# Thirteen instead of ten blocks loaded before the first wait, in a two-layer graph attention kernel

**Trace summary.** One profiled execution on the slowest core, in us unless ns is written; L12 is line 12 of the kernel. 1 busy time (PEld: TensorE's weight loads), 2 busy tenths in 40 slices (PEclk: granted clock), 3 DMA queues, 4 the chain that ended last, 5 costly groups with the idle time before them and its releaser, 6 DMA issues.

```text
span 891.3 us, 24265 instructions; the slowest of 8 cores (884.2 to 891.3 us)
## 1 busy us (share of the span) xinstructions
PE 724.8 (81%) x10782; PEld 675.3 (76%) x10782; DVE 698.6 (78%) x1285; ACT 179.6 (20%) x394; POOL 212.8 (24%) x119
## 2 busy tenths in 40 slices
PE   6977978898888888787888878788887988787993
PEld 2677868797788788686878868787877878687973
DVE  0499758889786886877689696878779797878987
ACT  3678970110010101001020100102020010102035
POOL 0000004333132150603306060431605051250000
PEclk9999999999999999999999999999999999999897
DMA  8989999999999999999999999999999999999900
GB/s 247 345 268 303 338 343 340 325 342 329 343 314 318 345 337 339 321 300 338 336 311 342 324 335 331 333 347 319 341 333 340 327 342 330 337 337 334 333 33 24
DMA packets 44376, 279.11 MB, mean 313 GB/s; under 512 B 5232, under 2 KB 6640, under 8 KB 11760
## 3 DMA queue, kind: packets, MB, share of 16 engines
q1 hardware_dynamic: 43552, 277.43, 92.6%
q10 hardware_dynamic: 720, 0.13, 0.1%
HBM read 277.02 MB, written 0.52 MB: 311 GB/s over the span
## 4 chain that ended last, share of the span: by engine, by line
DVE 35%; PE 27%; DMA 27%; issue 6%; POOL 2%; ACT 2%; SPq 0%; DVEq 0%; ACTq 0%
DMA raw<-adj 26%; PE psum L493 16%; DVE masks L989 15%; PE psum L567 6%; DVE late L1134 4%; POOL late L1324 2%; DVE late L1103 2%; DVE late L1156 2%; PE psum L412 2%; DVE y L1021 1%; DVE stats L1001 1%; DMA own<-xT 1%; DVE late L1083 1%; DVE rows L994 1%; PE psum L430 1%
## 5 line engine op out<-in xcount | busy, mean ns | idle before, releaser
L493 PE MATMUL psum<-rows,masks 128*128 128x129 f16 (+1 forms) x8192 | 531.5, 224 | 136.1 <-DVE masks L989 123.9
L493 PEld LDWEIGHTS psum<-rows,masks 128*128 128x128 bf16 x8192 | 499.6, 100 | 157.0 <-DVE masks L989 151.0
L989 DVE TENSOR_SCALAR masks<-raw,wg 128x2048 bf16<-128x2048 int32 (+1 forms) x250 | 336.3, 1356 | 79.6 <-DMA raw<-adj 69.8
L1324 POOL TENSOR_TENSOR late<-own,late 128x512 bf16<-128x512 fp8e4 x112 | 212.1, 1908 | 581.2 <-DVE late L1134 581.2
L567 PE MATMUL psum<-late 128*128 128x129 f16 x1792 | 120.7, 221 | 8.9 <-POOL late L1324 8.9
L567 PEld LDWEIGHTS psum<-late 128*128 128x128 bf16 x1792 | 109.3, 98 | 10.1 <-POOL late L1324 10.0
L1134 DVE SCALAR_TENSOR_TENSOR late<-es_bc,neg_ed,own 128x512 bf16<-128x512 f32 x112 | 107.8, 972 | 7.2 <-PE psum L567 5.9
L722 ACT ACTIVATE staged<-psum 128x258 f32<-128x258 f32 (+1 forms) x30 | 11.3, 384 | 449.4 <-PE psum L493 449.4
L1156 DVE SCALAR_TENSOR_TENSOR late<-late,factors,psum 128x387 f32<-128x387 f32 (+1 forms) x112 | 46.4, 475 | 43.1 <-PE psum L567 43.0
L710 ACT ACTIVATE own<-masks 128x2048 fp8e4<-128x2048 bf16 x32 | 59.9, 1899 | 4.7 <-DVE masks L989 4.7
L1103 DVE SCALAR_TENSOR_TENSOR late<-h,weights,late 128x128 f16<-128x128 f32 x128 | 36.9, 352 | 0.6
(11 more groups left out here) (139 smaller groups left out, 364.7 us busy)
## 6 DMA issues: line engine op xcount, KB each, us to landing
raw<-adj SPq DMA_DIRECT2D x242, 1024.0 KB, 10.4
late<-adj SPq DMA_DIRECT2D x10, 1024.0 KB, 13.0
own<-xT SPq DMA_DIRECT2D x16, 256.0 KB, 9.0
x_in<-x SPq DMA_DIRECT2D x16, 256.0 KB, 11.0
raw<-adj SPq DMA_DIRECT2D x8, 256.0 KB, 7.8
masks<-adj SPq DMA_DIRECT2D x1, 1024.0 KB, 11.8
rows<-adj SPq DMA_DIRECT2D x1, 1024.0 KB, 13.9
out<-masks SPq DMA_DIRECT2D x1, 256.0 KB, 2.3
```

The costliest lines, as they stand in the source:

```text
L493: last = nc.tensor.matmul(psum[:, sum_bank(c, half), pair * DE:pair * DE + width], mask[:, t * CW + i * P:t * CW + (i + 1) * P], rows[:, b ...
L989: nc.vector.tensor_scalar(masks[:, n % MASKS, part], raw_block(n)[:, part], 0.0, mask_w[:, b:b + 1], ALU.is_gt, ALU.mult).then_inc(masks_r ...
L1324: nc.gpsimd.tensor_tensor(mask1(c, s, 1), own[:, half, c * CT + t], mask1(c, s, 0), ALU.subtract).then_inc(mask_d_ready, 1)
```

**Old kernel.**

- three runs: 894.7 us median (893.41 to 896.25)
- profiled execution: 893.17 us; span 891.3 us on the slowest core, 884.2 to 891.3 on all
- TensorE busy: 724.8 us (81%)
- VectorE busy: 698.6 us (78%)
- ScalarE, GpSimd busy: 179.6 us, 212.8 us
- HBM read: 277.02 MB; 311 GB/s over the span
- VectorE idle before masks (L989): 79.6 us, most of it for blocks
- TensorE idle before L493: 136.1 us, most of it for masks
- chain that ended last: VectorE 35%, TensorE 27%, DMA 27%

**Task.**

```
x (8192, 128) f32, adj (8192, 8192) i32 of 0 and 1
layer 0:  inp = x @ W0;  e = tanh(inp + b0) @ a0          # mask also needs sum(tanh) != 0
          w = where(adj > 0, exp(e - max), 0);  x1 = layernorm(x + (w @ inp) / sum(w))
layer 1:  h = x1 @ W1;  s = leaky_relu(h @ a_src + (h @ a_dst).T, 0.01)
          att = softmax(where(adj > 0, s, -1e12));  out = layernorm(x1 + elu(att @ h))
```

**Change tried.** Four places instead of two are used only once: block 0 in `masks` and block 1 in the end of `rows` as before, block 2 in the part of `rows` ahead of block 1, block 3 in a new tensor `own_x1`, into which `es_bc` (the factor row) and `x1_own` (the core's own x1) are also put, so that it costs no room. `late` gets a fifth place, so nine places take turns, for blocks 4 to 27; the four of `raw` take over at block 28, the one used longest ago first. `rows` is thus covered from its middle on until block 2's mask is made, so the two writers of its second half wait for three masks, and ScalarE does so at block 8 and not 12.

```diff
-EARLY = 4
-RING = 24
+EARLY = 5
+ONCE = 4
+RING = 28
...
+        own_x1 = sb("own_x1", [P, GROUP * CW], F32)
...
+        slots = []
+        for n in range(BLOCKS):
+            if n < ONCE:
+                slots.append(RAW + EARLY + n)
+            elif n < RING:
+                slots.append((n - ONCE) % (RAW + EARLY))
+            else:
+                slots.append(min(range(RAW), key=lambda s: max(m for m in range(n) if slots[m] == s)))
         def raw_slot(n):
-            if n < 2:
-                return RAW + EARLY + n
-            return (n - 2) % (RAW + EARLY) if n < RING else n % RAW
+            return slots[n]
 
         def raw_block(n):
             s = raw_slot(n)
             if n == 0:
                 return masks[:, 1:3].rearrange("p s w -> p (s w)").bitcast(I32)
-            if n == 1:
-                return rows[:].rearrange("p t n d -> p (t n d)")[:, T * 2 * DE - 2 * GROUP * CW:].bitcast(I32)
+            if n in (1, 2):
+                end = T * 2 * DE - (n - 1) * 2 * GROUP * CW
+                return rows[:].rearrange("p t n d -> p (t n d)")[:, end - 2 * GROUP * CW:end].bitcast(I32)
+            if n == 3:
+                return own_x1[:].bitcast(I32)
             return raw[:, s] if s < RAW else early[:, s - RAW]
...
-        es_bc = sb("es_bc", [P, OWN, CW], F32)
-        x1_own = sb("x1_own", [P, OT, D], F32)
+        es_bc = own_x1[:, 0:OWN * CW].rearrange("p (h w) -> p h w", h=OWN)
+        x1_own = own_x1[:, OWN * CW:OWN * CW + OT * D].rearrange("p (t d) -> p t d", d=D)
...
-                if b == B - 4:
-                    act.wait_ge(masks_ready, 2)
+                if b == B // 2:
+                    act.wait_ge(masks_ready, 3)
...
                 if blocks.stop == B:
-                    dve.wait_ge(masks_ready, 2)
+                    dve.wait_ge(masks_ready, 3)
```

More of the change, by code:

```diff
@@ L282, in gat_kernel @@
         weights1_landed = sem("weights1_landed")
-        adj_landed = [sem(f"adj_landed{s}") for s in range(RAW + EARLY + 2)]
+        adj_landed = [sem(f"adj_landed{s}") for s in range(RAW + EARLY + ONCE)]
         tile_landed = [sem(f"tile_landed{t}") for t in range(IN_TILES * GROUP)]
@@ L1272, in _ @@
                     dve.wait_ge(x1_turned, OWN)
-                    steps.did(nc.vector.tensor_scalar(x1_own[:], x1_own[:], -1.0, None, ALU.add))
+                    steps.did(nc.vector.tensor_scalar(x1_own, x1_own, -1.0, None, ALU.add))
             flush(LAST - 1, 1)
```

**Outcome.** Run time stayed within half a per cent, down by 0.39%.

The changed kernel takes 891.22 us (median of 22 runs, 888.34 to 896.4) against 893.74 us for the kernel before (22 runs beside them). The medians lie 2.5 us apart; the ratio is 0.9961, 95% interval 0.9945 to 0.9978, which is 3.5 us faster (2.0 to 4.9), where 5.7 us were forecast. Ratios are taken from fast runs alone, and of the one profile in which a die had a lower granted clock (the run with one wait moved: 0.931 to 0.944 on cores 0 to 3) only the part up to block 32 is read.

A forecast was written before the change was run, and what follows sets the result against it. VectorE's masks, freeing places in the DMA queue, were taken to bound the kernel from 50 us, and transfers from about 106 us. Sum: 894.7 - 6.7 (hole filled) + 1.0 (hole left) = 889.0 us, range 886.8 to 892.6.

The forecast's parts named there:

- The first 106 us have a stretch in which the queue waits for VectorE, and transfers set the pace behind it.: Start-up: from 50 us VectorE's masks decide when places come free; from about 106 us transfers set the pace, at 342 GB/s.
- The hole between 50 and 90 us is worth 6.7 us, and 1 us of it stays.: Transfers from 50 to 90 us: 2.3 MB not moved, 6.7 us at 343 GB/s; 1 us estimated to stay.
- Three more places give 9.2 us of work.: DMA queue in the 50 to 90 us hole: three added blocks, 3.06 us each, give 9.2 us of work.
- Only about 1 us is won at first, and the rest by block 32.: VectorE's masks from 102.75 us: about 1 us won at first; the lead turned into time by block 32.
- The added waits for three masks cost nothing.: Before the rows' second half is written: no added wait should end late, since three masks exist by 51 us.
- Slower through the first column's steps (898 us).: Up to block 32: blocks only wait, first column's moved steps cost a few waits more, 898 us; chance of slower 0.03.

**Why the prediction was right, and where its size was off.**

The main cause: the transfers lead by one block more behind the wait for the mask of block 7. VectorE makes that mask at about 70 us with or without the change, 5.67 us behind the one before it (the masks of blocks 3 to 6 and 8 to 14 follow theirs at 2.5 to 3.6 us), since it works out the factors of blocks 8 to 15 in between. With eight places that take turns the wait holds block 15, with nine it holds block 16. One block takes 3.06 us, and the mask of block 28 came 3.4 us earlier, 0.3 us of it from an earlier start. With nine such places but only two used once, the kernel was as fast as the changed one (891.33 us, ratio to before 0.9951); with four used once but eight that take turns it was not faster than before (894.33 us, 0.9995). Two kernels that differ in the ninth place alone took 894.24 us without it and 891.33 us with it.

The prediction had the right stretch and direction, and a forecast gain of 5.7 us against 3.5 us measured. That 891.2 us lies in its range of 886.8 to 892.6 us is in part luck: the kernel before, from whose 894.7 us the sum starts, took 893.7 us over 22 runs, and two of the three places that it counted on brought nothing.

Point by point:

- *The first 106 us have a stretch in which the queue waits for VectorE, and transfers set the pace behind it.* Right. The lead won by 70 us stood in the masks from block 28 to block 253 (2.4 to 3.9 us, 0.3 us of it from the start).
- *The hole between 50 and 90 us is worth 6.7 us, and 1 us of it stays.* This step failed. It took every MB that the transfers fell short of 343 GB/s for idle time and filled it with the three added places. The means of the eight cores show 2.33 MB below that rate before and 1.37 MB after, so 4.0 us stayed, not 1.0. Two things make up most of it (the rest is 0.2 MB in each of the stretches from 50 to 60 and from 60 to 70 us). From 80 to 90 us the DMA engines were fully busy in both kernels and moved 3.2 MB per 10 us, no hole at all. And the hole from 70 to 80 us (2.77 MB moved before, 2.74 after, against 3.43) stayed whole: it stands behind the pause of VectorE, and the 13 blocks loaded before the first wait have been transferred by about 60 us (18.27 MB moved, 4.2 MB of it xT). The prediction named the pause, but priced it as a leftover, where it is the wait that sets the lead. The filled part, 0.96 MB, and 0.25 MB between 40 and 50 us make 3.5 us.
- *Three more places give 9.2 us of work.* The count was the wrong one. Of the three, one takes turns and is worth a block at every later wait; the other two are spent before the wait that matters. Moving just that wait, so that block 16 is issued behind the mask of block 8, lost 2.1 us of the 3.1 us that the mask of block 28 had won.
- *Only about 1 us is won at first, and the rest by block 32.* Right: 0.8 us at block 24, beyond the earlier start, and 3.1 us at block 28.
- *The added waits for three masks cost nothing.* Right: masks 2 to 22 all stand 0.28 or 0.29 us ahead of before, with nothing lost where the waits are.
- *Slower through the first column's steps (898 us).* It did not come; from block 28 on the masks stayed 2.4 to 3.9 us ahead.
- *The later hand-over to four places* was no term of the sum, and alone it changed nothing (894.24 us, 0.9999).

The page "DMA: Bandwidth & Descriptors" of the Trainium skill, section Specifications, gives about 358 GB/s as a core's limit from HBM. The trace's longer stretches stay below it: 344 GB/s from 120 to 140 us with the DMA engines fully busy, and 320 to 337 GB/s in the stretches of 100 us from 200 to 800 us after the change. A single core passes it in stretches of 10 us (385 GB/s on core 2 from 750 to 760 us after the change). It bears on why a hole costs time here: there was little room to win it back, and at 300 us the changed kernel was still 1.15 MB ahead (97.70 against 96.55 MB, mean of the cores).

Whether a lead of more than one block would also reach the masks by block 32 was not tried; at about 110 us VectorE already waits 3.03 us for TensorE.

**What to carry to other kernels.**

A ring of buffers is held up longest at one wait, the one where the consumer stands furthest behind the transfers' pace. To find it, take from the time at which the consumer ends step n the time of n transfers; the largest value marks the wait. In the kernel before (mean of the cores, 3.06 us a block) this gives 44.5 us for the mask of block 2, 45.4 us for block 6, 48.0 us for block 7, 47.5 us for block 8 and less behind it. Then count by how many blocks the change moves that wait. A place that is used once helps only up to its one use; a place that takes turns is worth a block at every wait.

Size a hole by the DMA share, not by the distance of GB/s from the best stretch. By the share (mean of the cores) the DMA engines stood idle for 4.75 us between 40 and 90 us before and for 1.54 us after, and the difference of 3.2 us is close to the 3.1 us that the masks won.

The Trainium skill's "Trainium Kernel Development and Optimization", section Best Practices, asks for double-buffering to overlap DMA with compute; the runs agree that depth pays, and show which depth: nine places that take turns instead of eight brought 3 us, while two more places that are used once (twelve blocks instead of ten before the first wait) brought nothing.

**What the runs showed of the hardware that was not expected.**

With the 16 engines fully busy by the profile the queue moved 320 and 322 GB/s in some stretches of 10 us (shares 1.03 and 1.02) and 342 in others (share 1.01). All kernels show the lower rate from 80 to 90 us (313 to 324 GB/s on their slowest cores). Why was not looked into; it made part of the supposed hole.

A core can make up for a late issue at a rate that no 10 us stretch between 20 and 150 us of the kernel before shows (there at most 355 GB/s): with block 16 issued one mask later, core 4 moved 375 GB/s from 70 to 80 us at a DMA share of 0.95, and kept 2.6 us of its lead, while core 0 moved 141 GB/s and kept 0.1 us. The runs do not show what decides it.
